# One transfer of a block's row maxima into one row of the query stack

## The diff under test

The maxima of a block's four heads go into a single row (partition 24 in the first attention, 48 in the second) under all four heads' columns, with one transfer. For that the four heads' columns of one half lie side by side, so the stack's second dimension becomes group and half. The queries' transfers and the clearing follow the new layout, and the planned order is made with a transfer time of 3.2 us instead of 4.2 us.

```diff
-            q_stack = lb("q_stack", [P, NG, HG, T], F16)
+            q_stack = lb("q_stack", [P, 2 * NG, HG, BANK], F16)
...
-                    g, h = divmod(2 * n, HG)
-                    clear(nc, q_stack[:, g:g + 1, h:h + 2, :])
+                    clear(nc, q_stack[:, n:n + 1, :, :])
...
-                    sp.dma_start(q_stack[rows, g, h, :], q_flat[rows, g, :]).then_inc(placed, 16)
+                    sp.dma_start(q_stack[rows, 2 * g:2 * g + 2, h, :], q_flat[rows, g, :]).then_inc(placed, 16)
...
-        return [self.q_stack[PITCH1 * h + ROWS1:PITCH1 * h + ROWS1 + 1, g, h, self.columns(half)] for h in range(HG)]
+        return self.q_stack[ROWS1:ROWS1 + 1, 2 * g + half, :, :].rearrange("p h t -> p (h t)")
...
-    order = mixed_order(todo, timed, S_BANKS, ST_BANKS, PROBS, len(plan.units(0)), 4.2, 0.0, aside_of_tail, NG - 1, 6)
+    order = mixed_order(todo, timed, S_BANKS, ST_BANKS, PROBS, len(plan.units(0)), 3.2, 0.0, aside_of_tail, NG - 1, 6)
...
-                    for h, row in enumerate(plan.max_row(a)):
-                        sp.dma_start(row, max_neg[h * HALF:(h + 1) * HALF, a, :]).then_inc(max_loaded[a], 16)
+                    sp.dma_start(plan.max_row(a), max_neg[:, a, :]).then_inc(max_loaded[a], 16)
...
-                        last = nc.tensor.matmul(at[:, col:col + width], q_stack[:, g, h, t * P:(t + 1) * P],
+                        last = nc.tensor.matmul(at[:, col:col + width], q_stack[:, 2 * g + half, h, i * P:(i + 1) * P],
...
-                        pe.wait_ge(max_loaded[b], 16 * HG)
+                        pe.wait_ge(max_loaded[b], 16)
...
-                                                q_stack[:, g, h, half * BANK + q0:half * BANK + q1], start=True, stop=True)
+                                                q_stack[:, 2 * g + half, h, q0:q1], start=True, stop=True)
...
-    def max_row(self, g, h):
-        stack, h = divmod(g * HG + h, PER2)
-        row = PITCH2 * h + ROWS2
-        return self.q_stack[row:row + 1, stack, h, :]
+    def max_row(self, g):
+        first = g * HG // PER2
+        return self.q_stack[ROWS2:ROWS2 + 1, first:first + HG // PER2, :, :].rearrange("p s h t -> p (s h t)")
...
-                for h in range(HG):
-                    sp.dma_start(scores.max_row(g, h), max_neg[h * QT:(h + 1) * QT, g, :]).then_inc(max_loaded[g], 16)
+                sp.dma_start(scores.max_row(g), max_neg[:, g, :]).then_inc(max_loaded[g], 16)
...
-                        pe.wait_ge(max_loaded[g], 16 * HG)
+                        pe.wait_ge(max_loaded[g], 16)
```

More of the change, by code:

```diff
@@ L863, in blocks @@
         return [(half, g) for half in range(2) for g in range(NG)]
-    def columns(self, half):
-        return slice(half * BANK, (half + 1) * BANK)
     def max_row(self, b):
         half, g = self.blocks()[b]
-        return [self.q_stack[PITCH1 * h + ROWS1:PITCH1 * h + ROWS1 + 1, g, h, self.columns(half)] for h in range(HG)]
+        return self.q_stack[ROWS1:ROWS1 + 1, 2 * g + half, :, :].rearrange("p h t -> p (h t)")
     def units(self, half):
@@ L1082, in _ @@
                     for h, i, k0, width, col, _ in plan.units(half)[u]:
-                        t = half * HALF + i
-                        last = nc.tensor.matmul(at[:, col:col + width], q_stack[:, g, h, t * P:(t + 1) * P],
+                        last = nc.tensor.matmul(at[:, col:col + width], q_stack[:, 2 * g + half, h, i * P:(i + 1) * P],
                                                 k_stack[:, g, k0:k0 + width], start=True, stop=True)
```

## The program it belongs to

```python
x = x + _L0_attn_a_ref(_layernorm(x, axis=-1), ...)   # causal, 16 heads of 8
x = x + _L0_ffn_ref(_layernorm(x, axis=-1), ...)      # 64 experts, 6 per token
x = x + _L0_attn_b_ref(_layernorm(x, axis=-1), ...)   # scores times exp(-0.01 |t - s|)
x = x + _L0_ffn_ref(_layernorm(x, axis=-1), ...)
# the core of the first attention
attn = jnp.einsum('bhqd,bhkd->bhqk', q, k) * scale
attn = jnp.where(causal, attn, -jnp.inf)
attn = jax.nn.softmax(attn, axis=-1)
out = jnp.einsum('bhqk,bhkd->bqhd', attn, v).reshape(B, T, C)
```

## Baseline

| | |
|---|---|
| time, median of 3 runs | 508.8 us |
| the profiled execution: its time / its span on the slowest core | 508.54 us / 506.8 us |
| spans of the 8 cores | 503.1 to 506.8 us |
| TensorE (PE) busy | 426.1 us (84%) |
| VectorE (DVE) busy | 353.9 us (70%) |
| ScalarE (ACT) busy | 306.2 us (60%) |
| GpSimd (POOL) busy | 186.1 us (37%) |
| issues of the maxima, first attention | 32, median 572 ns each |
| issues of the maxima, second attention | 16, median 558 ns each |

### Profiler output for the unedited kernel

One profiled execution on the slowest core, in us unless ns is written; L12 is line 12 of the kernel. 1 busy time (PEld: TensorE's weight loads), 2 busy tenths in 40 slices (PEclk: granted clock), 3 DMA queues, 4 the chain that ended last, 5 costly groups with the idle time before them and its releaser, 6 DMA issues. The chain is left out here.

```text
span 506.8 us, 8036 instructions; the slowest of 8 cores (503.1 to 506.8 us)
## 1 busy us (share of the span) xinstructions
PE 426.1 (84%) x2619; PEld 205.3 (41%) x2619; DVE 353.9 (70%) x964; ACT 306.2 (60%) x556; POOL 186.1 (37%) x218
## 2 busy tenths in 40 slices
PE   1866999899997799999999999656558878956996
PEld 0322433233333254444444444233314444534884
DVE  5499899898977567697657556556778777026674
ACT  2675886398986665755555555346326775844664
POOL 9005366032621236455555555434101011201564
PEclk9976899799999999999999999959576999985998
DMA  6335331203100081000000000000200000000000
GB/s 125 98 85 115 89 80 33 62 18 78 49 1 1 1 202 54 3 0 1 0 2 1 0 1 0 1 1 0 42 0 1 2 1 1 2 0 2 1 2 12
DMA packets 11594, 14.80 MB, mean 29 GB/s; under 512 B 2432, under 2 KB 10112, under 8 KB 11232
## 3 DMA queue, kind: packets, MB, share of 16 engines
q1 hardware_dynamic: 11552, 14.29, 11.7%
HBM read 12.53 MB, written 0.13 MB: 25 GB/s over the span
## 5 line engine op out<-in xcount | busy, mean ns | idle before, releaser
L2169 POOL TENSOR_TENSOR hl_moe<-hidden_moe,hh_moe 128x512 f16<-128x512 f32 (+1 forms) x99 | 98.9, 999 | 93.9 <-ACT hh_moe L1967 92.9
L1967 ACT ACTIVATE hh_moe<-hidden_moe 128x512 f16<-128x512 f32 (+1 forms) x99 | 55.5, 560 | 78.8 <-DVE hidden_moe L2117 76.9
L2117 DVE TENSOR_TENSOR hidden_moe<-ps,gated_moe 128x512 f32<-128x512 f32 (+1 forms) x96 | 57.9, 603 | 53.9 <-DVE gated_moe L2109 42.7
L1161 ACT ACTIVATE prob_attention<-ps 128x512 f32<-128x512 f32 x144 | 75.2, 606 | 23.6 <-PE ps L1109 23.3
L1084 PE MATMUL ps<-k_stack,q_stack 128*128 128x512 f16 (+1 forms) x192 | 56.1, 364 | 8.6 <-DVE half_max_attention L1254 4.5
L1254 DVE CUSTOM_DVE_ANT_0 junk_attention<-ps,w_causal 128x512 bf16<-128x512 f32 (+3 forms) x128 | 54.9, 484 | 5.1 <-PE ps L1084 4.8
L2109 DVE SCALAR_TENSOR_TENSOR gated_moe<-ps,act_g_moe 128x512 f32<-128x512 f32 (+1 forms) x96 | 57.0, 594 | 1.6 <-ACT act_g_moe L1989 1.1
L1989 ACT ACTIVATE act_g_moe<-ps 128x512 f32<-128x512 f32 (+1 forms) x99 | 50.5, 511 | 3.7 <-PE ps L1664 3.7
L1109 PE MATMUL ps<-q_stack,k_stack 128*128 128x512 f16 (+2 forms) x192 | 50.8, 342 | 1.3 <-ACT prob_attention L1161 1.0
L1662 PE MATMUL ps<-x_halves,wh 128*128 128x512 f16 x132 | 50.0, 379 | 0.0
L1663 PE MATMUL ps<-x_halves,wl 128*128 128x512 f16 x132 | 50.0, 379 | 0.0
(11 more groups left out here) (250 smaller groups left out, 719.1 us busy)
## 6 DMA issues: line engine op xcount, KB each, us to landing
raw_weights_attention<-in_experts SPq DMA_DIRECT2D x33, 192.0 KB, 2.7
w_pick<-in_pick SPq DMA_DIRECT2D x1, 1024.0 KB, 15.7
q_stack<-q_flat SPq DMA_DIRECT2D x16, 64.0 KB, 2.0
w_k_decay<-in_k_decay SPq DMA_DIRECT2D x1, 960.0 KB, 12.2
w_b_wu<-in_b_wu SPq DMA_DIRECT2D x1, 864.0 KB, 8.7
x_tok<-in_x SPq DMA_DIRECT2D x2, 256.0 KB, 4.1
q_stack<-max_neg_attention SPq DMA_DIRECT2D x32, 1.0 KB
w_b_wq<-in_b_wq SPq DMA_DIRECT2D x1, 512.0 KB, 6.6
```

The source lines that it names most:

```text
L1161: nc.scalar.activation(prob[:, n % PROBS, i, 0:width], bank(S_BANKS + t % ST_BANKS)[:, 0:width], ACT.Exp, scale=scale).then_inc(exp_done, 1)
L1967: nc.scalar.activation(hh[:, u % RING, :], hidden[:, u % RING, :], ACT.Copy).then_inc(high_done, 1)
L2117: nc.vector.tensor_tensor(hidden[:, u % RING, :], turn_bank("P", u)[:, 0:width], gated[:, u % RING, :], ALU.mult)\
L2169: nc.gpsimd.tensor_tensor(hl[:, u % RING, :], hidden[:, u % RING, :], hh[:, u % RING, :], ALU.subtract)\
```

## On the chip

New time over old: 1.0508, so slower.

The changed kernel took 534.42 us, median of 6 executions (533.87 to 535.4). Against the 508.6 to 508.8 us of the kernel before this is a ratio of 1.0508, with a 95% interval of 1.0482 to 1.0533: 5% more. The chip grants TensorE a clock of 0.81 in the first expert stage in some executions and not in others, with either kernel, and the executions compared differ in it. Besides its first three executions (508.63, 508.8 and 564.35 us) the kernel before has three further ones on record with this result, and they took 535.44, 564.16 and 534.37 us. No trace of the two at 564 us was kept, so what made them longer still is open.

The account below looks back on a forecast made before the run. The prediction took TensorE and VectorE together to bound the first attention stage. From 508.8 us it subtracted 1.0 us for the earlier transposed scores, all else at nothing, giving 507.8 us, range 505.2 to 510.2.

Parts of the forecast that it names:

- The base of the sum: Whole kernel: the time before, 508.8 us, less 1.0 us gained in the first attention, gives 507.8 us.
- The rival: First attention: new order interleaves worse, 0.3 us stall in each of 8 blocks, 2.4 us, ending at 510.2; no separate chance.
- The gain of 1.0 us: First attention, first block's hand-over: one issue saves about 1.96 us, maxima land near 47.5, transposed scores start about 1 us earlier.
- in the later blocks the transfer hides: First attention, later blocks: the transfer hides behind a full TensorE, so no gain was counted there.
- What was said to be free: Second attention: nothing gained, TensorE still on next group's scores; queries' placement in twice as many pieces: hidden before first use.

## Afterwards

### Why the prediction was wrong

The forecast was 507.8 us, in a range of 505.2 to 510.2, and the measured time was 534.42 us. The main cause is TensorE's clock in the first expert stage, which the change does not touch: 0.81 of full speed on six of eight cores, where the kernel before had been measured at full clock.

**The base of the sum.** "508.8 - 1.0 = 507.8" took the 508.8 us of the kernel before as what its stages cost, and put a change of the clock behind the first attention at nothing. This is the step that failed. On all eight cores of that profile TensorE had its full clock through the first expert stage, which it is not always granted. In the changed kernel's profile six cores had 0.81 there: from the first to the last of the experts' first products went 170.8 us on core 2 and 142.8 us on core 0, whose program is the same. These 28.0 us cover the whole of the measured slowdown (534.42 against 508.8, 25.6 us), and they do not come from the change. Run side by side on one chip, the kernel before took 510.06 us and the changed one 510.54, ratio to before 1.0004 (0.9996 to 1.0013). On another chip the kernel before itself took 535.79 us or more in each of 11 executions, while two kernels with half of the change each (one transfer with the old order; the new order with four transfers), with zeros for expert weights and every matmul kept, took 509.1 and 510.72 us there. So this clock differs between chips and executions, and it answers to the data that the dense products carry. The last is shown by way of the two halves only: neither kernel itself ran with zeros on that chip. Why one chip falls and another hardly does stays open.

The Trainium skill, "TensorE: Matmul & The Clock Gate", section "Seeing it yourself", describes a limiter on peak current that takes a whole die to 13/16 of its clock once a third core of it runs dense matmuls, holds it there while the load lasts, and is not tripped by all-zero operands. The trace agrees with the size (13/16 is 0.8125, measured 0.81) and with its lasting through the stage. The runs with zero expert weights mostly agree, but for one execution whose cores 0 to 3 ended at 539.4 to 541.6 us. By the page a die falls as a whole; here cores fell in pairs (cores 0 and 1 stayed at full clock while 2 and 3 of their die did not), and there the measurement decides.

**The rival.** The strongest way to a longer time was said to be a worse interleaving, 0.3 us in each of 8 blocks. The new order did not do that together with one transfer. With the four transfers of before it did something like it: that kernel took 510.72 us with zero weights, and on one core its matmuls waited 1.3 us for transfers and its weight loads 3.0 us, in four of the eight blocks.

**The gain of 1.0 us.** Its mechanism was right and its size too large. The issue fell from 2.61 to 0.57 us and the transfer landed near 47.6 us by estimate, as forecast (47.5). The transposed scores were said to start about 1 us earlier; from the end of the maxima to the first of their matmuls it is 3.13 us instead of 3.74, so 0.61. Over the whole first attention, on cores with the same clock, the change is worth about 0.75 us (129.5 against 130.2 us from the first block's maxima to the first expert product), so "in the later blocks the transfer hides" holds but for some 0.15 us. With zero expert weights on one chip the times differ by 1.53 us (507.42 against 508.95), and the part beyond 0.75 is not shown to be the change's own: a fall of the clock near 90 us lasted longer on six of eight cores in the one profile and on one in the other. One transfer without the new order is worth nothing measurable: it took 509.1 us, and its transposed scores still started 3.74 us after the maxima. With the true weights on the chip with little disturbance the mean core was 0.77 us shorter and the slowest core not at all.

**What was said to be free.** The second attention and the placing of the queries in twice as many pieces were put at nothing, and they cost and gained nothing. In the second attention the first transposed score starts 9.3 to 9.4 us after the maxima with either kernel, as it still stands behind the next group's scores. The maxima of the first block, which need the queries, were ready at 45.4 to 46.2 us before and at 45.5 to 45.9 us after (means of the eight cores of three profiles of each), so the placing delayed nothing.

### What to carry to other kernels

Before two times are compared, compare the granted clock of each core, stage by stage. Cores of one launch that run one program and end 27 us apart have already given the answer, and a comparison holds only between executions on the same chip with the same clock; where the clock disturbs one stage, zeros in its operands keep every instruction and mostly take that disturbance away, though what counts is the time with the true data, and there the gain was not seen. A gain below 1 us is best read from one event to the next on the same core (here from the maxima to the first transposed score), among cores with the same clock, as the ends of whole kernels carry every other fall of the clock. And a transfer and the planned order that assumes its time must be changed together: a shorter transfer without its order gained nothing (509.1 against 508.95 us), and the order without the transfer took 510.72 us (on another chip than the 508.95).

### What the runs showed of the hardware

- Besides 1.2 and 2.4 GHz, TensorE was granted 0.81 of full speed, for the whole of a dense 512-column stage; a matmul then took a median of 437 ns instead of 379.
- This fall comes on pairs of cores (0 and 1, 2 and 3, 4 and 5, 6 and 7), and how many pairs fall changes from execution to execution: one to three of the four in seven executions of the changed kernel. One pair is enough to make the time of the launch 534 us (533.87).
- Chips differ: the same kernel took a median of 510.03 us on one (27 executions of before, one over 530 us) and 536.29 us on another (11 executions, none under 535).
- A launch can be longer still: in an execution of 557.66 us of the kernel before, cores 6 and 7 had a mean clock of 0.803 and ended at 555.9 and 551.7 us.
- In the first attention the clock falls to 0.50 (1.2 GHz) near 90 us on every core of every profile, with true and with zero weights, and for longer on some cores: 0.88 or 0.76 as a mean from 88 to 102 us, and once 0.63. With the kernel before, the longer fall cost a core about 1.5 us (131.7 against 130.2 us from the first maxima to the first expert product), but for one core on which it cost nothing.
- The data matter: with the experts' weights zero, the stage ran at a clock of 1.00 in the two profiles taken on the very chip on which, in 11 executions, the true weights never let all eight cores do so.
